# Routing weights carried in the rows of a mixture-of-experts layer

## The chip, the cores and the metric

The kernel runs on one core of a Trainium2 chip. The metric is the device time of one execution in microseconds (us).

## What is computed

Inputs are 32 batches of 64 tokens with 128 features, and a context of the same shape. The first half is gated cross-attention with 16 heads, whose keys are the context and the normalised tokens. The second half is a mixture of experts with 8 experts, two per token, and a capacity of 320 rows per expert and choice:

```
x = x + tanh(g_xattn) * xattn(ctx, layernorm(x), mask)
x = x + tanh(g_ffn) * moe(layernorm(x))

moe: for k in range(2):
    eid, ew = top_k_idx[:, k], top_k_probs[:, k]      # ew sum to 1 over the two choices
    pos = rank of the token among those of the same expert, valid = pos < 320
    disp[eid, pos] = x                                # rows by expert
    y = (silu(disp @ wi_gate) * (disp @ wi_up)) @ wo  # per expert
    out += where(valid, ew * y[eid, pos], 0)
```

The routing weight ew, times tanh(g_ffn), thus multiplies every row that comes back from an expert.

## The kernel before

All work is written out by hand for five engines, which wait for one another's counters (semaphores); no scheduler orders it. There are 8 attention groups of 256 tokens. Each group also carries, two groups behind, the routing of an earlier group: `route` and `place` on VectorE find the two experts of each token and the slot of its row (`slot`), GpSimd counts tokens (`count_tokens`) and scatters the normalised rows with an indirect DMA (`scatter`) into `x_slots` in DRAM. A row of x_slots has 129 numbers: the 128 features and the token's number, by which the result is sent back.

`place` also computes the two weights of each token (`wts_g`), and GpSimd stores them for all tokens in `wts_all` and, for expert 7 alone, in `wts_late`.

Then come the 8 experts, 640 rows each. SP loads the rows of an expert into `xe` (two buffers) when VectorE has read the row numbers of the expert two before (`row_i`, semaphore `rows_done`). TensorE turns the rows (L1064), multiplies in 8 units of 320 columns, and turns the result back into `r_bank` in PSUM. VectorE copies it to `ye` in two pieces of 256 and 384 columns (`copy_rows`, L1401), and GpSimd sends it with indirect DMAs, 5 per expert: to `y_tokens` for experts 0 to 6 (L618), and to `y_late` for expert 7 (L614).

The tail adds everything up in four quarters of 512 tokens. When the rows of expert 6 have landed, SP loads the four quarters of the first choice and ScalarE's queue those of the second (`y_pick`). VectorE computes first choice times weight plus x1 in 16 pieces of 128 columns (L1440); ScalarE multiplies the second choice by its weight (L825); GpSimd adds the two in three quarters (L648) and VectorE in the last (L1445). When the rows of expert 7 have landed, the four quarters of `late` are loaded, two by SP and two by ScalarE's queue (L331); VectorE multiplies them by their weight and adds them (L1455), and SP stores each quarter (L440).

Of the kernel before, what the change touches and what calls it, by code (L numbers as in the profile page):

```python
# [36 lines left out]
ROW = D + 1  # L37
# [11 lines left out]
assert ROWS % P == 0 and CAP <= 512 and NG % 2 == 0  # L49


def flamingo_block(nc, x, ctx_in, mask, g_xattn, g_ffn, g1, b1, g2, b2, Wq, Wkv, Wout,
# [7 lines left out]
    with ExitStack() as ctx:  # L60
# [77 lines left out]
        wts_g = sb("wts_g", [P, TC, TOP_K])  # L138
        wts_all = sb("wts_all", [P, NT, TOP_K])
        wts_late = sb("wts_late", [P, NT, TOP_K])  # L140
        wt_late = sb("wt_late", [P, NT])
        row_i = sb("row_i", [P, 2, SC], U32)

# [89 lines left out]
        gap_done, ratio_done, wts_done = sem("gap_done"), sem("ratio_done"), sem("wts_done")  # L233
        onehot_done, pos_done, counts_step = sem("onehot_done"), sem("pos_done"), sem("counts_step")
        slot_done = sem("slot_done")
        x1_stored, in_x1, wts_kept = [sem("x1_stored0"), sem("x1_stored1")], sem("in_x1"), sem("wts_kept")
# [11 lines left out]
        late_empty, late_sent, late_kept = sem("late_empty"), sem("late_sent"), sem("late_kept")  # L248
        late_in = [sem(f"late_in{r}") for r in range(4)]
        late_weighed = sem("late_weighed")  # L250
        first_part_done, second_part_done = sem("first_part_done"), sem("second_part_done")
        both_done, last_both_done = sem("both_done"), sem("last_both_done")
        final_done, stored = sem("final_done"), sem("stored")

        def apart(eng):


            eng.sem_inc(waits_met, 1)
# [74 lines left out]

        @block.sync
        def _(sp):
# [26 lines left out]
            for n in range(2, 5):  # L362
# [4 lines left out]
                if n == 2:  # L367
                    sp.wait_ge(empty_ready, 2)
# [69 lines left out]
            for r in range(4):  # L438
                sp.wait_ge(final_done, 4 * r + 4)
                sp.dma_start(pairs_of_rows(out_flat[r * 512:(r + 1) * 512, :]), pairs(part[:, 4 * r:4 * r + 4])  # L440
                             ).then_inc(stored, 16)
# [4 lines left out]
        def _(pool):  # L446
# [8 lines left out]
            for s in (wts_kept, late_kept, counts_step, y_copied):  # L455
                pool.sem_inc(s, 1)
# [26 lines left out]
            pool.memset(empty[:, D:ROW], EMPTY).then_inc(empty_ready, 1)  # L483
# [67 lines left out]
            def count_tokens(n):  # L551
                pool.wait_ge(pos_done, n + 1)
                for c in range(TC):
# [99 lines left out]
        def _(act):  # L653
# [167 lines left out]
            act.wait_ge(wts_kept, NG + 1)  # L821
            for r in range(4):
# [334 lines left out]
        def _(dve):  # L1157
# [108 lines left out]
            def route(n):  # L1266
# [16 lines left out]
                dve.wait_ge(late_kept, n + 1)  # L1283
# [5 lines left out]
            PLACE = 9  # L1289
# [192 lines left out]
```

## Time and profile before

| | us |
|---|---|
| median of 3 runs | 418.23 |
| lowest and highest of them | 417.2, 418.42 |
| the profiled execution | 417.49 |
| its span, from the first to the last instruction | 415.7 |
| busy: TensorE | 377.0 (91%) |
| busy: VectorE | 304.6 (73%) |
| busy: ScalarE | 296.2 (71%) |
| busy: GpSimd | 204.2 (49%) |

Busy shares are means over stages that have different limits. PE is TensorE, PEld its weight load, DVE VectorE, ACT ScalarE, POOL GpSimd, SP the engine that only issues transfers; a q behind a name is the queue that it issues them from.

### The profile page before, as it was taken

The numbers are of one execution on the slowest core, as the hardware profiler recorded it, in microseconds if no ns is written. First come the engines' busy times: TensorE is split into PE (matmuls) and PEld (weight loads), VectorE is DVE, ScalarE is ACT, GpSimd is POOL, SyncE is SP. The second block draws the span as 40 slices with busy tenths as digits, with TensorE's granted clock in tenths as the row PEclk, the third lists the DMA queues.
The fourth block names the chain that finished last, engine by engine and source line by source line (L and its number), as shares of the span: only waits on it lengthen the run. The fifth ranks groups of instructions, "written<-read, shape, count | busy, mean of one in ns | idle before, by whom it ended". The sixth has DMA issues, their size and how long they took to land.

```text
span 415.7 us, 8891 instructions
## 1 busy us (share of the span) xinstructions
PE 377.0 (91%) x2830; PEld 346.3 (83%) x2830; DVE 304.6 (73%) x827; ACT 296.2 (71%) x962; POOL 204.2 (49%) x267
## 2 busy tenths in 40 slices
PE   7989899999999999999999999887799999999900
PEld 7977789899899889889889878676699998999900
DVE  2537667778878878888876776868777776777757
ACT  3669888888888888888888867646666666666540
POOL 5435525445674674764772653635103443455471
PEclk9999999999999999999999999996999999999975
DMA  6369000021143142130030030054501111220076
GB/s 188 104 130 154 27 0 2 25 73 45 39 122 96 45 134 75 44 107 13 13 102 14 16 114 2 14 156 149 179 0 48 51 55 51 60 64 27 20 228 203
DMA packets 38581, 31.06 MB, mean 75 GB/s; under 512 B 2952, under 2 KB 34961, under 8 KB 38544
## 3 DMA queue, kind: packets, MB, share of 16 engines
q1 hardware_dynamic: 34304, 24.82, 22.3%
q0 software_dynamic: 2304, 4.20, 3.1%
q10 hardware_dynamic: 1936, 1.58, 1.2%
q8 instruction: 19, 0.31, 0.3%
q14 instruction: 18, 0.15, 0.1%
HBM read 18.51 MB, written 12.62 MB: 75 GB/s over the span
## 4 chain that ended last, share of the span: by engine, by line
PE 72%; DVE 10%; POOL 5%; issue 5%; DMA 4%; ACT 3%; POOLq 0%; DVEq 0%; ACTq 0%; SPq 0%
PE q L837 14%; PE pxb L837 12%; PE sc L928 12%; PE yb L837 11%; PE tr L937 6%; PE sc L837 6%; DMA xe<-x_slots 2%; POOL probs L534 2%; DVE px L1182 2%; DVE part L1440 2%; PE sc L924 2%; PE q L880 1%; DMA y_pick<-y_tokens 1%; PE tr L1064 1%; PE rb L851 1%
## 5 line engine op out<-in xcount | busy, mean ns | idle before, releaser
L706 ACT ACTIVATE probs<-sc,neg_max 128x128 f32<-128x128 f32 x256 | 90.6, 366 | 33.6 <-DVE neg_max L1226 32.0
L534 POOL TENSOR_TENSOR probs<-probs,rsums 128x512 f32<-128x512 f32 x64 | 66.7, 1043 | 50.6 <-DVE rsums L1231 50.5
L618 POOL DMA_INDIRECT y_tokens<-ye,row_i x35 | 37.1, 1060 | 64.0 <-DMA y_tokens<-ye,row_i 23.4
L928 PE MATMUL sc<-XT,q 128*128 128x128 f32 x512 | 67.6, 275 | 0.0
L928 PEld LDWEIGHTS sc<-XT,q 128*128 128x128 f32 x512 | 62.7, 193 | 0.1
L837 PE MATMUL pxb<-probs_t,X 128*128 128x512 f32 x192 | 60.3, 422 | 2.0 <-DVE px L1182 1.9
L1226 DVE TENSOR_REDUCE neg_max<-sc 128x4 f32<-128x512 f32 x64 | 44.2, 691 | 21.8 <-PE sc L928 16.6
L837 PE MATMUL q<-lat_t,A 128*128 128x256 f32 x360 | 57.0, 295 | 1.1 <-DVE lat_t L1182 0.9
L837 PE MATMUL yb<-px,Bw 128*128 128x256 f32 x384 | 56.8, 286 | 0.7 <-ACT yt L723 0.5
L1182 DVE TENSOR_TENSOR probs_t<-tr,probs_t 128x512 fp32r<-128x512 f32 x64 | 43.9, 686 | 12.9 <-ACT probs_t L714 11.7
L706 ACT ACTIVATION_READ_ACCUMULATOR probs<-sc,neg_max 128x1 f32 x256 | 52.1, 204 | 0.0
L802 ACT ACTIVATE silu<-sc 128x320 f32<-128x320 f32 x64 | 28.0, 438 | 33.5 <-PE q L837 33.4
L837 PEld LDWEIGHTS yb<-px,Bw 128*128 128x128 f32 x384 | 50.0, 191 | 1.1 <-issue 0.7
L837 PEld LDWEIGHTS q<-lat_t,A 128*128 128x128 f32 x360 | 46.5, 190 | 1.5 <-DVE lat_t L1182 1.2
L1407 DVE TENSOR_TENSOR hid_full<-silu,q 128x320 f32<-128x320 f32 x64 | 31.2, 487 | 22.3 <-ACT silu L802 22.2
L1182 DVE TENSOR_TENSOR px<-pxb,px 128x512 fp32r<-128x512 f32 x64 | 43.6, 681 | 1.9 <-ACT px L719 1.9
L719 ACT CAST px<-pxb 128x512 fp32r<-128x512 f32 x64 | 38.5, 602 | 5.6 <-PE pxb L837 3.2
L937 PE MATMUL tr<-ident,probs 128*128 128x128 f32 x256 | 39.3, 276 | 3.5 <-POOL probs L534 3.2
L837 PE MATMUL sc<-xe_t,ewt 128*128 128x320 f32 x192 | 41.0, 322 | 0.5 <-DVE xe_t L1182 0.3
L837 PE MATMUL q<-xe_t,ewt 128*128 128x320 f32 x192 | 38.5, 309 | 0.0
L714 ACT CAST probs_t<-tr 128x512 fp32r<-128x512 f32 x64 | 37.9, 593 | 0.7 <-PE tr L937 0.5
L571 POOL DMA_INDIRECT x_slots<-xn,slot x32 | 32.5, 1014 | 11.5 <-issue 7.9
(191 smaller groups left out, 724.9 us busy)
## 6 DMA issues: line engine op xcount, KB each, us to landing
x_slots<-empty SPq DMA_DIRECT2D x1, 2580.0 KB, 16.9
xe<-x_slots SPq DMA_DIRECT2D x8, 322.5 KB, 3.6
y_tokens<-empty SPq DMA_DIRECT2D x2, 1024.0 KB, 6.5
ew_early<-in_L_ffn_wi_gate_dram SPq DMA_DIRECT2D x5, 256.0 KB, 2.9
ew_early<-in_L_ffn_wi_up_dram SPq DMA_DIRECT2D x5, 256.0 KB, 3.3
ew_early<-in_L_ffn_wo_dram SPq DMA_DIRECT2D x5, 256.0 KB, 4.1
tok<-in_ctx_dram SPq DMA_DIRECT2D x8, 128.0 KB
tok<-in_x_dram SPq DMA_DIRECT2D x8, 128.0 KB
```

Source lines behind the costliest of these rows:

```text
L534: pool.tensor_tensor(probs[:, i % 2], probs[:, i % 2], rsums[:, i % 2].unsqueeze(2).broadcast_to((P, PAIRS, P)), ALU.mult).then_inc(norm_d ...
L571: pool.indirect_dma_start(x_slots, bass.IndirectOffsetOnAxis(slot[:, p, i:i + 1], 0), xn[:, p, c], None, bounds_check=SLOTS - 1, oob_is_er ...
L618: pool.indirect_dma_start(y_tokens, bass.IndirectOffsetOnAxis(row_i[:, p, c:c + 1], 0), ye[:, p, c], None, bounds_check=TOP_K * N - 1, oob ...
L706: act.activation(probs[:, r, j], sc_bank[r][:, j * P:(j + 1) * P], ACT.Exp, bias=neg_max[:, r, j:j + 1], accum_out=sums[:, r, j:j + 1]).th ...
L714: act.copy(probs_t[:, i % 2, 0], tr_bank[:]).then_inc(tr_hi, 1)
L719: act.copy(flat(px[:, p, 0, b, 8 * hf:8 * hf + 8]), px_bank[:]).then_inc(px_hi, 1)
L837: mm = pe.matmul(o, w(a), v(b), start=start and t == 0, stop=stop and t == 2, **kw)
L928: mm = pe.matmul(s[:, j], flat(q[:, p, b, h:h + 2]), XT[:, p, b], start=False, stop=j == PAIRS - 1, skip_group_check=True)
L937: mm = pe.transpose(tr_bank[:, j * P:(j + 1) * P], probs[:, i % 2, j], ident[:])
L1182: dve.tensor_tensor(out_lo, full, hi.bitcast(F32), ALU.subtract).then_inc(done, 1)
L1226: dve.tensor_reduce(neg_max[:, i % 2], sc_bank[i % 2][:].rearrange("p (j k) -> p j k", j=PAIRS), AX_X, ALU.max, negate=True).then_inc(max_ ...
L1407: dve.tensor_tensor(hid_full[:, u % 4], silu[:, u % 2], q_bank[u % 2][:, 0:CAP], ALU.mult).then_inc(hid_done, 1)
```

## The change

The weights no longer stay in SBUF until the tail. `place` writes them into two more columns of the normalised rows, so that a row has 131 numbers, and they travel through x_slots. VectorE takes the weight of each row out of xe into `row_w` (for the first 64 partitions that of the first choice, for the others that of the second), and multiplies by it as the rows leave PSUM. The tables wts_g, wts_all, wts_late and wt_late and their semaphores go. The tail adds whole quarters, on VectorE but for late rows of quarter 2, which GpSimd adds and ScalarE's queue stores.

```diff
-ROW = D + 1
+ROW = D + 1 + TOP_K
...
-            pool.memset(empty[:, D:ROW], EMPTY).then_inc(empty_ready, 1)
+            pool.memset(empty[:, D:D + 1], EMPTY).then_inc(empty_ready, 1)
+            pool.memset(empty[:, D + 1:ROW], 0.0).then_inc(empty_ready, 1)
...
                     pool.wait_ge(counts_step, n * TC + c + 2)
-                pool.wait_ge(wts_done, n + 1)
-                apart(pool)
-                pool.tensor_tensor(wts_late[:, bass.ds(n * TC, TC), :], wts_g[:],
-                                   onehot[:, :, E - 1].rearrange("p (c k) -> p c k", k=TOP_K), ALU.mult
-                                   ).then_inc(late_kept, 1)
-                pool.tensor_copy(wts_all[:, bass.ds(n * TC, TC), :], wts_g[:]).then_inc(wts_kept, 1)
...
-            for r in range(3):
-                quarter = slice(4 * r, 4 * r + 4)
-                pool.wait_ge(first_part_done, 4 * r + 4)
-                pool.wait_ge(second_part_done, 4 * r + 4)
-                pool.tensor_tensor(part[:, quarter], part[:, quarter], y_pick[:, 1, quarter], ALU.add
-                                   ).then_inc(both_done, 1)
+            third = slice(8, 12)
+            pool.wait_ge(second_part_done, 3)
+            pool.wait_ge(late_in[2], 16)
+            pool.tensor_tensor(part[:, third], part[:, third], late[:, third], ALU.add).then_inc(third_done, 1)
...
-            act.wait_ge(wts_kept, NG + 1)
-            for r in range(4):
-                act.wait_ge(picked[1][r], 16)
-                for c in range(4 * r, 4 * r + 4):
-                    act.activation(y_pick[:, 1, c], y_pick[:, 1, c], ACT.Copy, scale=wts_all[:, c, 1:2]
-                                   ).then_inc(second_part_done, 1)
             act.wait_ge(late_sent, 16 * SC)
             for r in (1, 3):
                 load_late(act, r)
+            act.wait_ge(third_done, 1)
+            store(act, 2)
...
-                step(dve.scalar_tensor_tensor(moved[:], base_k[:], float(-SLOTS), valid[:], ALU.add, ALU.mult))
+                step(dve.scalar_tensor_tensor(moved[:], base_k[:], float(-SLOTS), valid[:], ALU.add, ALU.mult),
+                     dve.tensor_scalar(xn[:, p, :, D + 1:ROW], wts[:], tanhs[:, 1:2], None, ALU.mult))
                 dve.tensor_scalar(slot[:, p], moved[:], float(SLOTS), None, ALU.add).then_inc(slot_done, 1)
-                dve.wait_ge(wts_kept, n + 1)
-                dve.wait_ge(late_kept, n + 1)
-                dve.tensor_scalar(wts_g[:], wts[:], tanhs[:, 1:2], None, ALU.mult).then_inc(wts_done, 1)
...
                 dve.wait_ge(ye_done, e * 2 + piece + 1)
-                dst = flat(ye[:, p, slice(*BACK[piece])])
-                dve.tensor_copy(dst, r_bank[:, 0:dst.shape[1]]).then_inc(ye_copied, 1)
+                dve.wait_ge(rows_done, e + 1)
+                rows = slice(*BACK[piece])
+                count = BACK[piece][1] - BACK[piece][0]
+                dve.tensor_tensor(ye[:, p, rows], r_bank[:, 0:count * D].rearrange("p (c d) -> p c d", d=D),
+                                  row_w[:, p, rows].unsqueeze(2).broadcast_to((P, count, D)), ALU.mult
+                                  ).then_inc(ye_copied, 1)
...
                     dve.wait_ge(ye_free, e)
+                dve.tensor_copy(row_w[0:S, p], xe[0:S, p, :, D + 1])
+                dve.tensor_copy(row_w[S:P, p], xe[S:P, p, :, D + 2])
...
+            def quarter(r):
+                return slice(4 * r, 4 * r + 4)
+
             dve.wait_ge(in_x1, 16)
...
             for r in range(4):
                 dve.wait_ge(picked[0][r], 16)
-                for c in range(4 * r, 4 * r + 4):
-                    dve.scalar_tensor_tensor(part[:, c], y_pick[:, 0, c], wts_all[:, c, 0:1], x1_all[:, c],
-                                             ALU.mult, ALU.add).then_inc(first_part_done, 1)
...
+                dve.tensor_tensor(part[:, quarter(r)], y_pick[:, 0, quarter(r)], x1_all[:, quarter(r)], ALU.add
+                                  ).then_inc(first_part_done, 1)
+                dve.wait_ge(picked[1][r], 16)
+                dve.wait_ge(first_part_done, r + 1)
+                dve.tensor_tensor(part[:, quarter(r)], part[:, quarter(r)], y_pick[:, 1, quarter(r)], ALU.add
+                                  ).then_inc(second_part_done, 1)
+            dve.wait_ge(second_part_done, 4)
+            for r in LAST_SUMS:
                 dve.wait_ge(late_in[r], 16)
-                for c in range(4 * r, 4 * r + 4):
-                    dve.scalar_tensor_tensor(part[:, c], late[:, c], wt_late[:, c:c + 1], part[:, c],
-                                             ALU.mult, ALU.add).then_inc(final_done, 1)
+                dve.tensor_tensor(part[:, quarter(r)], part[:, quarter(r)], late[:, quarter(r)], ALU.add
+                                  ).then_inc(final_done, 1)
```

`LAST_SUMS` is (0, 1, 3); SP stores these quarters in that order.

The end of VectorE's program, before, from the last expert's row numbers (L1422) and its last rest of the hidden layer (L1182) to the tail:

```order
L1422 CAST row_i<-xe 128x5
L1182 TENSOR_TENSOR hid<-hid_full,hid 128x320
L1401 COPY ye<-rb 128x256
L1401 COPY ye<-rb 128x384
L1436 TENSOR_TENSOR wt_late<-wts_late 128x16
L1440 SCALAR_TENSOR_TENSOR part<-y_pick,wts_all,x_all 128x128 x16
L1445 TENSOR_TENSOR part<-part,y_pick 128x512
L1455 SCALAR_TENSOR_TENSOR part<-late,wt_late,part 128x128 x16
```

And of the change, from the same place:

```order
L1411 COPY row_w<-xe 64x5
L1412 COPY row_w<-xe 64x5
L1414 CAST row_i<-xe 128x5
L1171 TENSOR_TENSOR hid<-hid_full,hid 128x320
L1389 TENSOR_TENSOR ye<-rb,row_w 128x256
L1389 TENSOR_TENSOR ye<-rb,row_w 128x384
...
L1431 TENSOR_TENSOR part<-y_pick,x_all 128x512
L1435 TENSOR_TENSOR part<-part,y_pick 128x512
L1440 TENSOR_TENSOR part<-part,late 128x512 x3
```

Two copies stand ahead of the row numbers, each copy of rows has a second input, and the tail has 8 sums of 512 columns (the pair L1431, L1435 comes four times) and three more, where there were 33 smaller and one of 512.

On VectorE in `place`, the rows that end at the slot numbers, before:

```order
L1312 TENSOR_TENSOR wts<-ratio,wts 128x2
L1314 SCALAR_TENSOR_TENSOR moved<-base_k,valid 128x4
L1315 TENSOR_SCALAR slot<-moved 128x4
L1318 TENSOR_SCALAR wts_g<-wts,tanhs 128x4
L1182 TENSOR_TENSOR ewt<-q,ewt 128x512
```

And of the change:

```order
L1300 TENSOR_TENSOR wts<-ratio,wts 128x2
L1302 SCALAR_TENSOR_TENSOR moved<-base_k,valid 128x4
L1303 TENSOR_SCALAR xn<-wts,tanhs 128x2x2
L1304 TENSOR_SCALAR slot<-moved 128x4
L1171 TENSOR_TENSOR ewt<-q,ewt 128x512
```

The multiplication by tanh(g_ffn) moved from behind the slot numbers to ahead of them.

## Rows read from the trace of the kernel before

**Rows 1.** Windows of attention groups and of two experts: us, busy of each engine

```profile
90.00:268.00 178.00, 173.84 (x1357) 156.69 (x1356) 142.28 (x415) 144.95 (x531) 104.09 (x135) 1.00 0.21 62
...
320.00:344.00 24.00, 24.00 (x171) 23.94 (x171) 18.08 (x44) 15.43 (x41) 11.10 (x11) 1.00 0.18 48
```

**Rows 2.** Chain of waits, then VectorE's timeline in the tail: start, us

```profile
400.89 7.06 DVE part L1440 x12
...
407.97 0.69 DVE L1445 TENSOR_TENSOR part<-part,y_pick 128x512 f32<-128x512 f32 x1
408.82 4.29 DVE L1455 SCALAR_TENSOR_TENSOR part<-late,wt_late,part 128x128 f32<-128x128 f32 x16 [0.16 <-issue]
```

**Rows 3.** Queues and ScalarE in the tail: timeline (start, us), then tiles

```profile
404.83 0.88 SPq L331 DMA_DIRECT2D late<-y_late  x2
...
L331 ACTq DMA_DIRECT2D late<-y_late x2: 458/473/488, 404.8 to 405.3; - x2
...
L825 ACT ACTIVATE y_pick<-y_pick,wts_all x16: 384/386/402, 399.6 to 405.4; 128x128 f32<-128x128 f32 x16
```

**Rows 4.** DMA issues at 404.82, 405.3, 400.86, and stores: size, us to landing

```profile
late<-y_late SPq DMA_DIRECT2D x1, 256.0 KB, 3.5
late<-y_late ACTq DMA_DIRECT2D x1, 256.0 KB, 4.1
...
late<-y_late SPq DMA_DIRECT2D x1, 256.0 KB, 4.7
late<-y_late ACTq DMA_DIRECT2D x1, 256.0 KB, 5.0
...
y_late<-ye,row_i POOLq DMA_INDIRECT x1, 4.0
...
out_dram<-part SPq DMA_DIRECT2D x4, 256.0 KB, 2.1
```

**Rows 5.** Timeline of GpSimd and VectorE in the tail

```profile
400.86 0.98 POOL L614 DMA_INDIRECT y_late<-ye,row_i  x1 [0.30 <-issue]
...
403.89 1.31 POOL L648 TENSOR_TENSOR part<-part,y_pick 128x512 f32<-128x512 f32 x1 [0.76 <-DVE part L1440]
404.01 1.61 DVE L1440 SCALAR_TENSOR_TENSOR part<-y_pick,wts_all,x_all 128x128 f32<-128x128 f32 x2
```

**Rows 6.** Timeline of place in the last two groups, VectorE and GpSimd

```profile
276.65 0.17 DVE L1315 TENSOR_SCALAR slot<-moved 128x4 uint32<-128x4 f32 x1
276.73 0.23 DVE L1318 TENSOR_SCALAR wts_g<-wts,tanhs 128x4 f32<-128x4 f32 x1
...
277.27 0.19 POOL L562 COPY wts_all<-wts_g 128x4 f32<-128x4 f32 x1
277.99 1.00 POOL L571 DMA_INDIRECT x_slots<-xn,slot  x1 [0.53 <-issue]
...
286.55 0.17 DVE L1315 TENSOR_SCALAR slot<-moved 128x4 uint32<-128x4 f32 x1
...
287.58 0.97 POOL L571 DMA_INDIRECT x_slots<-xn,slot  x1 [3.55 <-DVE slot L1315]
```

**Rows 7.** Experts: timeline of row numbers and turns, then landings of xe

```profile
334.61 1.13 POOL L618 DMA_INDIRECT y_tokens<-ye,row_i  x1 [0.30 <-issue]
...
334.80 0.16 DVE L1424 TENSOR_TENSOR row_i<-xe,row_offset 128x5 uint32<-128x5 f32 x1
...
339.26 0.60 PE L1064 MATMUL tr<-ident,xe 128*128 128x128 f32 x4
...
352.04 0.63 PE L1064 MATMUL tr<-ident,xe 128*128 128x128 f32 x4 [0.97 <-DMA xe<-x_slots]
...
DMA to landing us min/median/max: 3.0/3.6/5.2
```

**Rows 8.** VectorE by form, 296 to 396: count, busy us, mean ns, idle

```profile
L1407 DVE TENSOR_TENSOR hid_full<-silu,q 128x320 f32<-128x320 f32 x64 | 31.2, 487 | 22.3 <-ACT silu L802 22.2
...
L1401 DVE COPY ye<-rb 128x384 f32<-128x384 f32 x7 | 3.9, 550 | 0.0
```

More of the change, by code:

```diff
@@ L48 @@
 HEADS_OF_SLOT_LAST = {0: (0, 3), 1: (3, 6), 2: (6, 8), 3: (8, 11), 4: (11, 14), 5: (14, 16)}
-assert ROWS % P == 0 and CAP <= 512 and NG % 2 == 0
+assert ROWS % P == 0 and CAP <= 512 and NG % 2 == 0 and CAP == S * SC
 def flamingo_block(nc, x, ctx_in, mask, g_xattn, g_ffn, g1, b1, g2, b2, Wq, Wkv, Wout,
@@ L137, in flamingo_block @@
         wts = sb("wts", [P, TC, TOP_K])
[L138 to L141, printed above, removed]
         row_i = sb("row_i", [P, 2, SC], U32)
+        row_w = sb("row_w", [P, 2, SC])
         with ExitStack() as second:
@@ L332, in load_late, with store @@
                           ).then_inc(late_in[r], 16)
+        LAST_SUMS = (0, 1, 3)
+        def store(eng, r):
+            eng.dma_start(pairs_of_rows(out_flat[r * 512:(r + 1) * 512, :]), pairs(part[:, 4 * r:4 * r + 4])
+                          ).then_inc(stored, 16)
         @block.sync
@@ L367, in _ @@
                 if n == 2:
-                    sp.wait_ge(empty_ready, 2)
+                    sp.wait_ge(empty_ready, 3)
                     sp.dma_start(x_slots.rearrange("(c p) d -> p c d", p=P),
@@ L437, in _ @@
                 load_late(sp, r)
-            for r in range(4):
-                sp.wait_ge(final_done, 4 * r + 4)
-                sp.dma_start(pairs_of_rows(out_flat[r * 512:(r + 1) * 512, :]), pairs(part[:, 4 * r:4 * r + 4])
-                             ).then_inc(stored, 16)
+            for done, r in enumerate(LAST_SUMS):
+                sp.wait_ge(final_done, done + 1)
+                store(sp, r)
             sp.wait_ge(stored, 64)
@@ L451, in const @@
                 count[0] += 1
-            for s in (wts_kept, late_kept, counts_step, y_copied):
+            for s in (counts_step, y_copied):
                 pool.sem_inc(s, 1)
@@ L820, in _ @@
             pick(act, 1)
-            act.wait_ge(wts_kept, NG + 1)
-            for r in range(4):
-                act.wait_ge(picked[1][r], 16)
-                for c in range(4 * r, 4 * r + 4):
-                    act.activation(y_pick[:, 1, c], y_pick[:, 1, c], ACT.Copy, scale=wts_all[:, c, 1:2]
-                                   ).then_inc(second_part_done, 1)
             act.wait_ge(late_sent, 16 * SC)
@@ L1287, in route @@
                 assert done[0] == ROUTE
-            PLACE = 9
+            PLACE = 10
             def place(n, p):
@@ L1430, in _ @@
             copy_rows(E - 1, 1, 1)
+            def quarter(r):
+                return slice(4 * r, 4 * r + 4)
             dve.wait_ge(in_x1, 16)
-            dve.wait_ge(wts_kept, NG + 1)
-            dve.wait_ge(late_kept, NG + 1)
-            dve.tensor_tensor(wt_late[:], wts_late[:, :, 0], wts_late[:, :, 1], ALU.add).then_inc(late_weighed, 1)
             for r in range(4):
                 dve.wait_ge(picked[0][r], 16)
-                for c in range(4 * r, 4 * r + 4):
-                    dve.scalar_tensor_tensor(part[:, c], y_pick[:, 0, c], wts_all[:, c, 0:1], x1_all[:, c],
-                                             ALU.mult, ALU.add).then_inc(first_part_done, 1)
-            dve.wait_ge(first_part_done, NT)
-            dve.wait_ge(second_part_done, NT)
-            quarter = slice(NT - 4, NT)
-            dve.tensor_tensor(part[:, quarter], part[:, quarter], y_pick[:, 1, quarter], ALU.add
-                              ).then_inc(last_both_done, 1)
-            dve.wait_ge(late_weighed, 1)
-            for r in range(4):
-                if r < 3:
-                    dve.wait_ge(both_done, r + 1)
-                else:
-                    dve.wait_ge(last_both_done, 1)
+                dve.tensor_tensor(part[:, quarter(r)], y_pick[:, 0, quarter(r)], x1_all[:, quarter(r)], ALU.add
[6 more added lines that the diff above has]
+            for r in LAST_SUMS:
                 dve.wait_ge(late_in[r], 16)
-                for c in range(4 * r, 4 * r + 4):
-                    dve.scalar_tensor_tensor(part[:, c], late[:, c], wt_late[:, c:c + 1], part[:, c],
-                                             ALU.mult, ALU.add).then_inc(final_done, 1)
+                dve.tensor_tensor(part[:, quarter(r)], part[:, quarter(r)], late[:, quarter(r)], ALU.add
+                                  ).then_inc(final_done, 1)
 _INS = ['x', 'ctx_1024', 'mask_BxS2_bk0', 'g_xattn', 'g_ffn', 'L0_xattn_g1', 'L0_xattn_b1', 'L0_xattn_g2',
```

11 lines of the change are left out of this document (4 added, 7 removed).

## The prediction

> **What bounds the kernel now.** I read the windows by stage first, to see which engine fills which stage. In the attention groups TensorE works 173.84 of 178 us, and in two whole experts 24.00 of 24.00 [rows 1]. What the change does on VectorE, ScalarE and GpSimd in those stages costs time only where TensorE would come to wait for it. The chain of waits shows where TensorE no longer decides: behind the loads of y_pick come twelve VectorE sums of L1440 (7.06 us from 400.89), and the timeline of VectorE carries on with one whole-quarter sum of 0.69 us and sixteen sums with late rows, 408.82 to 413.11 [rows 2]. The span ends at 415.7, 2.59 us behind that last sum. So the last 15 us, but for the last store, are a VectorE chain, and that is where the change takes work away. The question is what stands right behind that chain. The queues' rows answer it: the loads of late are started at 404.83 on SP and 404.8 on ScalarE's queue, once the scatters to y_late have landed, and the second ones at about 405.27 and 405.3 [rows 3]. From issue to landing they took 3.5 and 4.1 us, and 4.7 and 5.0 us [rows 4]. Late rows of quarters 0 to 3 were thus there at 408.33, 408.94, 409.97 and 410.3. VectorE was ready for them at 408.7. So what stands 2.8 us ahead of the chain's end (410.3 against 413.11) is the last late load, and it can't come sooner by this change.
>
> **The tail, step by step.** Removed: 16 sums of L1440, three GpSimd sums, 16 weightings on ScalarE, one sum over wts_late, and 16 sums of L1455. Added: eleven plain sums of 512 elements on VectorE and one on GpSimd; VectorE's one of that size took 0.69 us [rows 2]. Eight of them belong to the picks. ScalarE's last weighting began at 405.4 and lasts 0.39, and it does four per quarter, so the last pick had landed by 404.2 [rows 3]; two sums behind it end before 405.8. So picks are done over 2 us before the first late row (408.33), and the pick part of the chain costs nothing any more; if it were half as fast it would still be hidden.
>
> What decides now is late. VectorE adds quarter 0 from 408.4 to 409.1 and quarter 1 to 409.8. GpSimd adds quarter 2 as it lands, 409.97, plus the 1.31 us that such a sum took there [rows 5]: 411.3, and ScalarE's queue stores it. VectorE's quarter 3 is there at 410.3, in the middle of GpSimd's sum. That matters: from 404.01 on two VectorE sums took 1.61 us together, where 16 of the same size follow each other at 0.27 in L1455 (4.29/16), and a GpSimd sum ran from 403.89 to 405.20 [rows 2, 5]. The stalled one waited for GpSimd, about 1.0 us, till some 0.2 us ahead of GpSimd's end. So quarter 3 waits to 411.15 and ends at 411.85. With the same 2.59 us behind it the span ends at 414.45. The two last stores now start 0.5 us apart, while before they came 1.07 us apart (four sums of L1455), each 256 KB and 2.1 us to landing [rows 4]; I add 0.25 for the overlap: 414.7, which is 1.0 us off. Bounds: if VectorE isn't held (late rows in another order, or VectorE first), GpSimd's 411.3 is last and 1.8 us come off; if the stores get fully in each other's way, 0.7.
>
> The page "SBUF — State Buffer" of the Trainium skill, section "SBUF: two separate sides", has a rule for this: VectorE and GpSimd share a pair of ports that is locked for a whole instruction, when VectorE has two inputs in SBUF or runs in a two-port mode, and whichever starts first has it. By it quarter 3 waits to 411.3 rather than 411.15 and the span ends 0.15 later. The row of the stalled sum agrees with it.
>
> **Weights in the rows.** Each row of x_slots grows from 129 to 131 numbers, 1.6%: the transfer of a whole expert took 3.6 us in the middle case [rows 7], so at most 0.06 us more. Where TensorE turns the next expert's rows (339.26) the load had been started at about 335.0, behind row_i (334.80 + 0.16), so it landed at 338.6, 0.7 us early. In one of the experts it was late by 0.97 us (352.04), with a load of 5.2 us [rows 7]. The two copies into row_w stand ahead of row_i. Small instructions without a wait between them follow each other at 0.08 us (slot at 276.65, wts_g at 276.73) [rows 6], so row_i comes 0.16 us later: the normal experts keep 0.5 us, the late one gets 0.2 us worse if it comes again. For hid_full of the next expert the 0.16 us are hidden by VectorE's own idle time, 22.3 us over 64 [rows 8], 0.35 each.
>
> Weighting where rows leave PSUM: a copy of 384 columns took 550 ns; a sum from PSUM and SBUF of 320 columns 487 ns [rows 8]. From 320 to the 512 columns of the sum in the tail it is 204 ns more, 1.06 per column, so 64 columns more are 0.07: 0.55 us, so the multiplication costs as much as the copy. Above: had it been as dear as 512 columns (0.69 in SBUF) it would be 0.14 more per expert, also hidden. In the last expert there is no cover: the 0.16 us reach the scatter to y_late, 0.1 us.
>
> **The scatters to y_late.** VectorE's sums of picks are now 0.69 long instead of 0.27, and they fall on GpSimd's last two scatters (the last at 400.86, 0.98 us) [rows 5]. Each could wait for one such sum: 0 to 1.4 us. But the last scatter took 4.0 us to land [rows 4], and the others queue behind the picks, so I take 0.1.
>
> **Place.** Weights are now written between moved and slot. The writer needs 0.23 us as wts_g did, so slot is 0.15 us later. Where GpSimd waits for it this counts. After the last group it does: slot at 286.55, scatter at 287.58 [rows 6], then the loads and expert 0. In the group before, GpSimd had wts_late and wts_all between; the latter at 277.27 to 277.46 and the scatter at 277.99. Without them the scatter comes 0.86 after slot's end, as in the last group (286.72 to 287.58): slot ends at 276.97, scatter at 277.83, 0.16 earlier, which goes on to the last group. Together 0; one more place in group 7 waits for slot, so I take 0.1 in sum, between -0.2 and 0.5. In the other groups GpSimd loses two small instructions, which cover nothing: TensorE is full there [rows 1]. The memset more at the start lies ahead of work that waits for input.
>
> **Sum.** 417.49 (profiled: span 415.7 and 1.79 around it) - 1.0 + 0.1 (last copies) + 0.1 (scatters) + 0.1 (place) = 416.8. That is 0.7 less. The median of the runs shown, 418.23, is 0.74 above the profiled run, which lies within the three (417.2 to 418.42). From the median I would get 417.5; I forecast the middle, 417.1. Own range 416.5 to 417.8.
>
> **Rivals.**
> (1) Quarter 3 isn't held: 1.8 off in place of 1.0. For it: quarter 3's load was the slowest at 5.0 us and could as well be the faster one. Against: GpSimd starts 0.3 us ahead. Time: 417.49 - 1.8 + 0.3, half the shift up, 416.3. Chance 0.30.
> (2) The scatters to y_late are held by the longer VectorE sums, twice 0.69: late loads, and all behind, 1.4 later. 417.1 + 1.3 = 418.4, no change. The rows that speak against it are those of short overlaps: a GpSimd scatter with row_i within it took 1.13 us against 0.98 [rows 5, 7]. Chance 0.15.
> (3) Slower: the copies into row_w are held by GpSimd's scatter, which is under way in every expert as row_i comes (334.61 to 335.74) [rows 7]. They would start 0.94 us later; the next load would land at 339.6 + 0.1, 0.45 after TensorE wants it; hid_full comes 0.6 us late beyond its idle time. At 0.5 us in each of five experts, and 0.9 in the last, 417.1 + 3.4 = 420.5; it decides from 0.4 us per copy, where the 0.7 us of room are gone. Against it: row_i itself took 0.16 us inside the same scatter. Chance 0.12.
> By the rule of the Trainium skill cited above, the scatter would keep a two-port copy out for its whole length; what comes of it is rival 3.
> (4) The late load of one expert (0.97 us) is chance: it vanishes (416.1) or comes twice (418.1). Chance 0.06.
> Forecast: 0.37.
>
> **How the numbers follow.** About 0.3% (1.25 us) is what a measurement of this kernel can tell from no change. Faster by more: 0.85 of rival 1, a fifth of the forecast, half of rival 4: 0.37. Slower by more: rival 3 (0.12), and 0.05 of rival 2 and the forecast, where the upper bounds of place and of the scatters come together and the median sits high: 0.17. Within: 0.46. The range leaves out rival 3 and the far ends of rival 1: 415.6 to 418.8.
>
> **What would show it.** The profile after should have its first late sum at about 408.4 into the same stage, VectorE idle ahead of it; the third quarter on GpSimd about 1.3 us; quarter 3 with a duration near 1.5 us (held) or 0.69 (rival 1). Late loads should be issued within 0.2 us of where they were, counted from the last row scattered to y_tokens; 1 us or more means rival 2. Copies into row_w over 0.3 us mean rival 3. ye at 0.55 us for 384 columns, TensorE full in the experts. I am wrong if late loads are much quicker or slower when VectorE is quiet, or if TensorE shows new waits.

## The result, and the profile after

| | before | after |
|---|---|---|
| median of 20 runs each, us | 417.48 | 419.1 |
| lowest and highest | 416.0, 419.41 | 417.93, 421.33 |
| ratio, 95% interval | | 1.0039 (1.0023 to 1.0055) |
| profiled execution, us | 417.49 | 420.29 |
| its span, us | 415.7 | 418.5 |

The change makes the kernel slower by 0.39% (0.23 to 0.55%), some 1.6 us. The forecast was 417.1 us, 0.7 us faster, with a range of 415.6 to 418.8. Most of the steps that it costed are seen in the trace as costed; what made the time is a step that it never looked at.

TensorE in the stages that it fills, by windows (us from the span's start, length, busy us and count of TensorE, its weight load, VectorE, ScalarE and GpSimd, granted clock, DMA share, GB/s), after:

```profile
90.00:268.00 178.00, 173.29 (x1358) 156.51 (x1356) 141.92 (x415) 145.44 (x532) 101.72 (x121) 1.00 0.21 62
...
320.00:344.00 24.00, 24.00 (x171) 23.96 (x170) 18.91 (x49) 15.19 (x40) 10.53 (x10) 1.00 0.17 48
```

Against [rows 1] nothing has moved: full in the experts, 173.3 of 178 us in the attention groups. VectorE's operations that the change added or altered there, by form:

```profile
L1389 DVE TENSOR_TENSOR ye<-rb,row_w 128x384 f32<-128x384 f32 x7 | 3.8, 550 | 0.0
...
L1412 DVE COPY row_w<-xe 64x5 f32<-64x5 f32 x8 | 1.4, 169 | 0.1
L1411 DVE COPY row_w<-xe 64x5 f32<-64x5 f32 x8 | 1.2, 155 | 0.0
```

The weighting takes 550 ns where the copy took 550 [rows 8]. A copy into row_w takes 155 or 169 ns (153 to 171 over all of them), although in seven of the eight experts both copies fall inside a scatter of GpSimd (the copy at 336.51, for example, inside the one from 336.33 to 337.45). So none of them waits for a scatter.

The tail by the timelines of the engines (start, us). SP, the issues of late rows and of stores:

```profile
405.95 0.88 SPq L326 DMA_DIRECT2D late<-y_late  x2
...
412.85 0.37 SPq L332 DMA_DIRECT2D out_dram<-part  x1
```

VectorE, the last sum of picks and the three sums with late rows, then GpSimd's sum:

```profile
406.22 0.69 DVE L1435 TENSOR_TENSOR part<-part,y_pick 128x512 f32<-128x512 f32 x1
409.43 1.29 DVE L1440 TENSOR_TENSOR part<-part,late 128x512 f32<-128x512 f32 x2 [2.52 <-DMA late<-y_late]
411.37 1.46 DVE L1440 TENSOR_TENSOR part<-part,late 128x512 f32<-128x512 f32 x1 [0.64 <-DMA late<-y_late]
...
411.02 1.26 POOL L642 TENSOR_TENSOR part<-part,late 128x512 f32<-128x512 f32 x1 [7.79 <-DMA late<-y_late]
```

Counted from the issue of the late loads (404.83 before, 405.95 after) the last VectorE sum ends at 6.88 us (412.83), where before it was 8.28 (413.11, [rows 2, 3]). So the chain that the change shortens is 1.4 us shorter. But the program doesn't end with it. Behind the kernel's own instructions each engine has one more instruction, called DRAIN, of line L60. VectorE's and GpSimd's, by their line (duration in ns, then start), followed by what SP, which closes the program, waited for there:

```profile
L60 POOLq DRAIN  x1: 7268/7268/7268, 411.0 to 411.0; - x1
L60 DVEq DRAIN  x1: 1497/1497/1497, 411.4 to 411.4; - x1
...
SPq L60 <- PEq L60: 3.0, 1, 3.0
SPq L60 <- DMA out_dram<-part: 2.0, 1, 2.0
```

GpSimd's row and SP's two, of the kernel before:

```profile
L60 POOLq DRAIN  x1: 7315/7315/7315, 405.9 to 405.9; - x1
...
SPq L60 <- DMA out_dram<-part: 1.8, 1, 1.8
SPq L60 <- PEq L60: 0.2, 1, 0.2
```

GpSimd's DRAIN starts with its last sum and lasts 7.3 us. Before, the sum began at 405.96 and took 1.30, so the DRAIN ended at 413.2, 6.0 behind it, while the last store was still on its way (it landed 0.2 us ahead of the common end at 415.5). After, the last sum of GpSimd is one with late rows; it ends at 412.28, the DRAIN at 418.3, again 6.0 behind. All stores have landed at 415.3, and for 3.0 us the program waits for nothing but GpSimd. The row names PEq, but TensorE's DRAIN had ended at 397.2 and ScalarE's and VectorE's at 412.9 (VectorE's less than 0.1 us behind its last sum); GpSimd's alone ends where the wait does. A wait of 0.2 us is left in this row even in the kernels where GpSimd's DRAIN is long over.

The 2.8 us between the two profiled spans therefore split like this: 0.8 up to the issue of the picks (395.79 and 396.61), 0.3 from there to the issue of the late rows (9.04 and 9.34), -1.1 from there to the last landed store (10.5 and 9.35), +2.8 behind it (0.4 and 3.2). The first of them is chance, as far as the experiments tell (below); the rest comes to +2.0 us, where the medians give 1.6 (1.0 to 2.3 by the interval).

### The profile page after: what moved, and what is told of

The parts are those of the page before. It is cut to its first block, busy times and chain, and to the rows that moved or that the text cites. A ratio compares the mean times of both kernels' runs of the same rounds, so it can differ in the third digit from the quotient of the medians.

```text
span 418.5 us, 8829 instructions
## 1 busy us (share of the span) xinstructions
PE 376.3 (90%) x2830; PEld 346.3 (83%) x2830; DVE 302.2 (72%) x820; ACT 291.5 (70%) x946; POOL 200.0 (48%) x250
## 4 chain that ended last, share of the span: by engine, by line
PE 73%; DVE 8%; DMA 5%; POOL 5%; issue 4%; ACT 3%; SPq 1%; ACTq 0%; POOLq 0%; DVEq 0%
PE q L826 14%; PE pxb L826 13%; PE yb L826 12%; PE sc L917 11%; PE sc L826 7%; PE tr L926 6%; POOL probs L535 2%; DVE px L1171 2%; PE sc L913 2%; DMA wkv_sb<-in_L_xattn_Wkv_dram 1%; DMA late<-y_late 1%; PE rb L1117 1%; PE tr L1053 1%; DMA xe<-x_slots 1%; PE rb L840 1%
## 5 line engine op out<-in xcount | busy, mean ns | idle before, releaser
L1215 DVE TENSOR_REDUCE neg_max<-sc 128x4 f32<-128x512 f32 x64 | 44.2, 691 | 21.9 <-PE sc L917 15.9
```

Of the source, the lines that this page charges most:

```text
L1215: dve.tensor_reduce(neg_max[:, i % 2], sc_bank[i % 2][:].rearrange("p (j k) -> p j k", j=PAIRS), AX_X, ALU.max, negate=True).then_inc(max_ ...
```

## The experiments

**Theory A**: GpSimd's last DRAIN ends 6 us behind GpSimd's last work, and the change moved that work to where it decides the program's end. Rivals: the 3 us are those of the last stores or of something else at the end, or it is the weights in the rows that cost the time. The column "picks to end" is the length of the span from the issue of the picks on; it leaves out the part in which runs differ by chance (the picks were issued anywhere between 394.40 and 398.36).

| kernel | ratio to before (95%) | by ratio, us | picks to end, us | against before |
|---|---|---|---|---|
| before | 1 | | 19.9 | |
| after | 1.0039 (1.0023 to 1.0055) | +1.6 | 21.9 | +2.0 |
| e1 third on VectorE | 0.9967 (0.9943 to 0.9991) | -1.4 | 18.3 | -1.6 |
| e2 before, late memset | 1.0007 (0.9982 to 1.0033) | +0.3 | 20.2 | +0.3 |
| e3 tail only | 1.0056 (1.0037 to 1.0075) | +2.3 | 21.3 | +1.3 |
| e4 tail only, on VectorE | 0.9963 (0.9939 to 0.9987) | -1.5 | 17.8 | -2.1 |
| e5 sums behind scatters | 0.997 (0.995 to 0.999) | -1.3 | 18.2 | -1.7 |
| e6 first quarter on GpSimd | 0.9995 (0.9971 to 1.0019) | -0.2 | 20.1 | +0.2 |
| e7 weights in rows only | 0.9984 (0.9958 to 1.001) | -0.7 | 19.5 | -0.4 |
| e8 GpSimd only waits | 1.0016 (0.9995 to 1.0037) | +0.7 | 20.0 | +0.1 |
| e9 rows taken earlier | 0.9963 (0.994 to 0.9986) | -1.5 | 18.4 | -1.6 |
| e10 long rows, copied | 0.9974 (0.9948 to 1.0001) | -1.1 | 18.2 | -1.8 |
| e11 tail only, shifted | 0.9974 (0.9945 to 1.0004) | -1.1 | 18.0 | -1.9 |

The two columns of differences agree within 1 us in every line. They differ most for e3, where 0.4 us more of the time lies outside the span (418.42 less 416.2, where the kernel before has 417.49 less 415.7). The picks were issued at 396.6 on average in the seven kernels with weighted rows and at 396.5 in the other six, so nothing points to the change as the cause of the 0.8 us between the two profiles up to that point.

**e1, the third quarter's late sum on VectorE.** The kernel after, but GpSimd has no sum left, and SP stores all four quarters.

```diff
-        LAST_SUMS = (0, 1, 3)
+        LAST_SUMS = (0, 1, 2, 3)
...
-            third = slice(8, 12)
-            pool.wait_ge(second_part_done, 3)
-            pool.wait_ge(late_in[2], 16)
-            pool.tensor_tensor(part[:, third], part[:, third], late[:, third], ALU.add).then_inc(third_done, 1)
...
-            act.wait_ge(third_done, 1)
-            store(act, 2)
```

> The changed kernel with one part undone: late rows of quarter 2 are added by VectorE (four late sums there, in order, all four stored by SP), so GpSimd's last instruction is again its last scatter to y_late. Theory A (the end of the program waits for GpSimd's drain, which took 7.27 us from the start of GpSimd's last sum and ended 3 us behind the landing of the last store): the drain now starts with the last scatter, near 402, and ends well before the last store lands; the time behind that landing shrinks from 3.3 to about 0.4 us, the span by 2.5 to 3.0 us, and against the kernel before the ratio is 0.996 to 0.999. Theory B (the weights in the rows cost the time upstream, 0.8 us and more ahead of the picks, and the tail's end is a chance of the profiled execution): the ratio stays at 1.003 to 1.005.

Measured: 416.68 us where before took 417.64 beside it, ratio 0.9967. SP's issue of the late loads, VectorE's four late sums, GpSimd's DRAIN, and SP's wait for the engines:

```profile
404.33 0.87 SPq L326 DMA_DIRECT2D late<-y_late  x2
...
407.57 1.29 DVE L1433 TENSOR_TENSOR part<-part,late 128x512 f32<-128x512 f32 x2 [2.49 <-DMA late<-y_late]
409.12 1.29 DVE L1433 TENSOR_TENSOR part<-part,late 128x512 f32<-128x512 f32 x2 [0.26 <-DMA late<-y_late]
...
L60 POOLq DRAIN  x1: 9710/9710/9710, 397.7 to 397.7; - x1
...
SPq L60 <- PEq L60: 0.2, 1, 0.2
```

GpSimd's last work is now its last scatter, which ends at 401.43; the DRAIN ends at 407.4, again 6.0 behind, and hidden. One sum of 1.3 us moved from an engine with nothing else to do to the one that has the chain takes some 3 us off (1.0039 to 0.9967). Between the two profiles it is 3.6 from the picks on (21.9 to 18.3): 2.8 of them are the wait for GpSimd, the rest is a last store that lands sooner. VectorE has room for it: its four sums follow the landings, and the last ends 6.08 us behind the late issue (404.33), sooner than the 6.88 of the kernel after, as none of them is held by GpSimd.

**e2, before with one tiny memset late on GpSimd.** It tests the cause alone: the change isn't in it.

```diff
+            pool.wait_ge(late_in[2], 16)
+            pool.memset(minus_half[:, 0:1], -0.5)
```

> The kernel before with one thing added: behind its three sums GpSimd waits for late rows of quarter 2 and then sets one column of a table that nobody reads any more. No other engine waits for it. Theory A: GpSimd's drain then starts near 410.0 and ends near 417.3, so the span grows by 1.5 to 2.0 us (ratio 1.004 to 1.005), though the instruction itself takes 0.1 us. If the drain depends on the size of the last instruction, it is shorter than 7.3 us and the ratio stays nearer 1.000. Theory B: no change, 0.999 to 1.001.

Measured: 1.0007. GpSimd's timeline, its DRAIN, and SP's wait:

```profile
411.76 0.10 POOL L651 MEMSET minus_half<- 128x1 f32 x1 [2.47 <-DMA late<-y_late]
...
L60 POOLq DRAIN  x1: 6077/6077/6077, 411.7 to 411.7; - x1
...
SPq L60 <- PEq L60: 0.8, 1, 0.8
```

The time doesn't settle it: 1.0007 (0.9982 to 1.0033) is also what the rival expected (theory B above, by which the cost is that of the weights in the rows, and this kernel has none). The row does: an operation of 0.10 us exposes 0.6 us of waiting (0.8 where 0.2 were). The size was expected at 1.5 to 2.0, and that was a miss. The expectation took the whole 7.3 us for the DRAIN's own. This row mends that: 7.3 is the last sum of 1.3 plus 6.0, and with a memset of 0.10 in it the DRAIN lasts 6.08. It ends 10.9 us behind the late issue (406.93), where the last store of before had landed at 10.5.

**e8, GpSimd only waits.** e1, and GpSimd waits at its end for the third quarter's late rows, with no work behind the wait.

```diff
+            pool.wait_ge(late_in[2], 16)
+            apart(pool)
```

(`apart` only counts a semaphore of GpSimd itself.)

> The version with all late sums on VectorE, and GpSimd, behind its last scatter, waits for late rows of quarter 2 and counts a semaphore up, without any work of its own. If the 6.0 us run from the end of GpSimd's last piece of work (a scatter that ends near 401.5), they are over by 408 and the ratio stays at 0.9967. If the drain takes its 6.0 us from when GpSimd's queue comes to it, it runs from about 409.5 to 415.5 while the last store lands at 412.8: 2.5 to 3 us longer, ratio 1.002 to 1.004.

```profile
L60 POOLq DRAIN  x1: 5952/5952/5952, 408.3 to 408.3; - x1
...
SPq L60 <- PEq L60: 2.3, 1, 2.3
```

With no work at all behind the wait it is still 5.95 us, and SP waits 2.3: 1.0016 against e1's 0.9967, 2.0 us where 2.5 to 3 were expected. So the 6.0 us aren't the tail of some work. Nor is it the store on ScalarE's queue that the kernel after has: here SP issues all four. Here they run from the moment when GpSimd's queue reaches the DRAIN with all work done, and a mere wait for late data is enough to make it the end of the program.

**e6, the first quarter on GpSimd.** As the kernel after, but GpSimd adds the quarter whose late rows come first.

```diff
-        LAST_SUMS = (0, 1, 3)
+        LAST_SUMS = (1, 2, 3)
...
-            third = slice(8, 12)
-            pool.wait_ge(second_part_done, 3)
-            pool.wait_ge(late_in[2], 16)
+            third = slice(0, 4)
+            pool.wait_ge(second_part_done, 1)
+            pool.wait_ge(late_in[0], 16)
...
-            store(act, 2)
+            store(act, 0)
```

> The changed kernel with the first quarter's late rows on GpSimd in place of the third's (VectorE adds quarters 1, 2, 3; ScalarE's queue stores quarter 0). By the rule that GpSimd's drain ends 6.0 us behind the end of its last instruction, GpSimd's sum moves 1.5 us ahead with the landing of its load, so the drain ends about 1.5 us earlier, near 10.9 us behind the issue of the late loads (12.3 in the changed kernel), still behind the last store's landing (about 8.5 to 9.3). Ratio 0.999 to 1.001, between that of the changed kernel (1.0039) and that of the version with all late sums on VectorE (0.9967). If another cause makes the end late, it stays at 1.004.

```profile
407.73 0.87 SPq L326 DMA_DIRECT2D late<-y_late  x2
...
411.03 1.26 POOL L642 TENSOR_TENSOR part<-part,late 128x512 f32<-128x512 f32 x1 [6.23 <-DMA late<-y_late]
...
SPq L60 <- PEq L60: 1.5, 1, 1.5
```

Counted from the late issue (407.73), the sum starts at 3.3 us where in the kernel after it started at 5.07. The exposed wait falls from 3.0 to 1.5, and the ratio from 1.0039 to 0.9995. The price follows the place of GpSimd's last work, as theory A has it.

**e3 and e4, the tail alone.** The kernel before with the tail of the change (whole quarters, plain sums); rows of 129 numbers and plain copies out of PSUM, so that the routing weights are left out of the result. e3 leaves the third quarter to GpSimd as the change does, e4 gives it to VectorE as e1 does; between them lies the edit shown under e1.

```diff
-                for c in range(4 * r, 4 * r + 4):
-                    dve.scalar_tensor_tensor(part[:, c], late[:, c], wt_late[:, c:c + 1], part[:, c],
-                                             ALU.mult, ALU.add).then_inc(final_done, 1)
+                dve.tensor_tensor(part[:, quarter(r)], part[:, quarter(r)], late[:, quarter(r)], ALU.add
+                                  ).then_inc(final_done, 1)
```

> The kernel before with the tail of the changed one (whole quarters, third quarter's late rows on GpSimd and stored by ScalarE's queue); rows stay at 129 numbers, the weight tables are still made but the weighting is left out. Theory A: the stores land 1.0 to 1.5 us earlier than before, but GpSimd's drain holds the end, so the ratio is 1.003 to 1.005. Theory B: the tail alone gains, 0.996 to 0.998, and all the loss is in the weights in the rows.

> As the tail alone (weighting left out, rows of 129 numbers), with the third quarter's late rows added by VectorE and stored by SP. Theory A: no drain at the end, ratio 0.995 to 0.998. The difference to the first of these four is the cost of the weights in the rows: 0.1 to 0.4 us if my steps for it hold, 1 us or more by theory B.

Of e3:

```profile
SPq L60 <- PEq L60: 3.0, 1, 3.0
```

1.0056 (a little above the 1.003 to 1.005 expected) and 0.9963: the tail alone is as slow as the whole change, and with GpSimd out of it as quick as e1. The same 3.0 us is exposed as in the kernel after.

**e7, weights in the rows only.** The other half: the upstream part of the change with the tail of before, so that the weights are applied twice. The upstream edits of the change are all there, shown above from ROW on; wts_g and its tables stay.

```diff
-ROW = D + 1
+ROW = D + 1 + TOP_K
...
+        row_w = sb("row_w", [P, 2, SC])
...
+                dve.tensor_copy(row_w[0:S, p], xe[0:S, p, :, D + 1])
+                dve.tensor_copy(row_w[S:P, p], xe[S:P, p, :, D + 2])
```

> The kernel before with the upstream part of the change alone: rows of 131 numbers, the weights written in place, taken out into row_w, and multiplied as rows leave PSUM; the tail and its tables are those of before, so the weights are applied twice. GpSimd's last sum is where it was. My steps for this part give 0.1 to 0.4 us (ratio 1.000 to 1.001); if the 0.8 us by which the changed kernel was late at its picks in the profile are its work, 1.002.

```profile
SPq L60 <- PEq L60: 0.2, 1, 0.2
```

0.9984 (0.9958 to 1.001; expected 1.000 to 1.001), SP's wait for the engines back at 0.2 us. The upstream part costs nothing that shows in the time. e1 against e4, which differ in that part alone, say the same: 0.9967 and 0.9963.

**e5, sums of picks behind the scatters.** e1, in which VectorE starts adding picks only when GpSimd has issued its last scatter, to see whether the longer sums hold the scatters and so the late loads (rival 2).

```diff
+            pool.memset(minus_half[:, 0:1], -0.5).then_inc(all_issued, 1)
...
+            dve.wait_ge(all_issued, 1)
```

> The version with all late sums on VectorE, and VectorE's eight sums of picks wait until GpSimd has issued its last scatter to y_late (a one-column memset behind it on GpSimd gives the signal). If those sums hold the scatters (the last two took 1.30 and 1.09 us beside them against 0.97 alone), all five now take 0.97 to 0.98 us, the loads of late are issued 0.3 to 0.5 us earlier counted from the issue of the picks, and the ratio to the kernel before falls from 0.9967 to 0.995 to 0.996. The rival: the last scatter lands when the picks' transfers have passed, so earlier issue gives nothing, 0.9967 again; or the picks' sums now end behind the landing of late rows of quarter 0, which would cost up to 0.5 us.

The last two scatters, in the kernel after and then in e5:

```profile
400.43 1.31 POOL L609 DMA_INDIRECT y_late<-ye,row_i  x1 [0.30 <-issue]
402.05 1.18 POOL L609 DMA_INDIRECT y_late<-ye,row_i  x1 [0.30 <-issue]
```

```profile
401.90 0.97 POOL L610 DMA_INDIRECT y_late<-ye,row_i  x1 [0.30 <-issue]
403.18 0.97 POOL L610 DMA_INDIRECT y_late<-ye,row_i  x1 [0.30 <-issue]
```

In the kernel after they are held, by 0.34 and 0.21 us, and it costs nothing that can be measured (ratio 0.997, as the rival of that expectation had it): with nothing held (e5) the late loads are issued 9.32 us behind the picks, with the scatters held 9.34 (after) and 9.42 (e1). e4 has 1.18 and 1.44 us and the shortest stretch of all, 8.93.

**e9, e10 and e11, the 0.3 us ahead of the late loads.** In all seven kernels with weighted rows the stretch from the issue of the picks to that of the late rows is 9.32 to 9.42 us (e9 included); in the four of before, e2, e3 and e4 it was 8.93 to 9.11. In the last expert the changed kernels have the two copies into row_w right ahead of its last rest of the hidden layer. In the kernel after:

```profile
394.41 0.15 DVE L1411 COPY row_w<-xe 64x5 f32<-64x5 f32 x1
394.58 0.17 DVE L1412 COPY row_w<-xe 64x5 f32<-64x5 f32 x1
394.76 0.17 DVE L1414 CAST row_i<-xe 128x5 uint32<-128x5 f32 x1
394.84 0.48 DVE L1171 TENSOR_TENSOR hid<-hid_full,hid 128x320 fp32r<-128x320 f32 x1
```

e9 is e1 with these copies one unit earlier in the last expert:

```diff
+                    if e == E - 1 and u == 6:
+                        take_rows(e, p)
...
-                dve.tensor_copy(row_w[0:S, p], xe[0:S, p, :, D + 1])
-                dve.tensor_copy(row_w[S:P, p], xe[S:P, p, :, D + 2])
...
+                if e < E - 1:
+                    take_rows(e, p)
```

(`take_rows` holds the two copies and that of the row numbers. They read `xe` in SBUF, and u counts the units of 320 columns; the text below, which calls them copies out of PSUM and the units row transposes, has both wrong.)

> The kernel of e1 with one edit: in the last expert the copies of the routing weights out of PSUM, and that of the row numbers, are taken after the seventh unit of its row transposes instead of after the eighth, so they no longer stand between the last transposed rows and the last product. Theory A (the 0.3 us that the changed kernels take longer from the issue of the picks to that of the late quarter is these copies, ahead of the last expert's rows): picks' issue to late issue falls from 9.3 or 9.4 us to 9.0 or 9.1, GpSimd's last DRAIN stays hidden (end of it at least 2 us before the last store lands), ratio to the kernel before 0.996, where e1 had 0.9967. Rival: the copies are hidden by the picks' own transfers, and the stretch stays at 9.3 or more; ratio 0.997. Either difference is within what the front of the program varies by chance (4 us between runs in when the picks are issued), so the stretch in the profile decides, and not the ratio.

SP's issues in e9:

```profile
395.84 1.91 SPq L322 DMA_DIRECT2D y_pick<-y_tokens  x4
405.21 0.88 SPq L326 DMA_DIRECT2D late<-y_late  x2
```

9.37 us: no shorter, although the first scatter to y_late now starts 0.20 us ahead of the picks' issue, as in before (395.63 against 395.79), and no longer 0.01. Theory A of that expectation, that the copies are the 0.3 us, has fallen. Of its rival only the number fits (9.3 or more); that the picks' transfers hide the copies isn't shown. Two more kernels ask what is left. e10 is e1 with plain copies out of PSUM and no row_w (weights left out, rows still 131 long):

```diff
-                dve.tensor_tensor(ye[:, p, rows], r_bank[:, 0:count * D].rearrange("p (c d) -> p c d", d=D),
-                                  row_w[:, p, rows].unsqueeze(2).broadcast_to((P, count, D)), ALU.mult
-                                  ).then_inc(ye_copied, 1)
+                dst = flat(ye[:, p, slice(*BACK[piece])])
+                dve.tensor_copy(dst, r_bank[:, 0:dst.shape[1]]).then_inc(ye_copied, 1)
...
-                dve.tensor_copy(row_w[0:S, p], xe[0:S, p, :, D + 1])
-                dve.tensor_copy(row_w[S:P, p], xe[S:P, p, :, D + 2])
```

> The kernel of e1 without row_w: rows of 131 numbers still travel through x_slots, but the rows are copied out of PSUM as before, so the routing weights are left out of the result. Seven kernels with the weights in the rows took 9.32 to 9.42 us from the issue of the picks to that of the late quarter, four without them 8.93 to 9.11, and taking the copies of row_w out of the last expert's way did not change it. If the copies and the multiplication are the cause in some other way, this stretch falls to 9.0 or 9.1; if the rows' length or what it moves in DRAM is the cause, it stays at 9.3 or more. Ratio to the kernel before 0.996 in either case.

e11 is e4 with an unused tensor behind x_slots (weights left out):

```diff
+        spare = nc.dram_tensor("spare", (SLOTS, 2), F32).ap()
```

> The kernel of e4 (rows of 129 numbers, no multiplication, the tail's sums on VectorE, weights left out) with one unused tensor of 5120 x 2 numbers declared behind x_slots in DRAM. If it is only the place of y_tokens and y_late in DRAM that costs 0.3 us, picks' issue to late issue rises from 8.93 to 9.2 or more; if it is the rows themselves, or if an unused tensor takes no room, it stays at 8.9 to 9.1. Ratio to the kernel before 0.996 in either case.

SP's issues in e10, then in e11:

```profile
397.85 1.91 SPq L322 DMA_DIRECT2D y_pick<-y_tokens  x4
406.97 0.87 SPq L326 DMA_DIRECT2D late<-y_late  x2
```

```profile
396.47 1.91 SPq L327 DMA_DIRECT2D y_pick<-y_tokens  x4
405.59 0.87 SPq L331 DMA_DIRECT2D late<-y_late  x2
```

9.12 us in both. That e11 stays there says nothing on the place in DRAM, unless the unused tensor does take room. e10 has the long rows and not the stretch, so as far as one profile of each kernel tells, the 0.2 to 0.3 us go with row_w and the multiplication, and neither with the rows' length nor with where the copies stand in the last expert. The evidence is thin: the two groups lie 0.2 us apart (9.12 and 9.32), and within them the kernels differ by 0.1 and 0.2. By which way it comes isn't shown. The DMA engines are busy for about 0.8 of this stretch (0.82 from 397 to 402 us, 0.75 from 402 to 406, in the kernel after).

## Why the prediction was wrong

**What bounds the kernel: right as far as it goes.** TensorE up to the last expert, then a chain of VectorE. Where it asked what stands right behind that chain it looked at the late loads alone. On the other branch to the end, GpSimd's, it had no row.

**The tail's work: right.** Picks were to be added before 405.8 with room to spare; they were, with 2.52 us of idle time ahead of the first late row. Quarter 3 was to be held by GpSimd's sum to 0.2 us ahead of that sum's end and to end 7.02 us behind the late issue. It took 1.46 us where a sum takes 0.69, so it was held to 412.14, 0.14 ahead of GpSimd's end (412.28), and ended at 6.88. With the stores, 1.0 us less was forecast up to the end; up to the last landed store it was 1.1 less. On how long a sum is held, the Trainium skill, page "SBUF — State Buffer", section "SBUF: two separate sides", has the shared ports locked for the whole instruction, which gives 0.15 us later, 412.97; the row of 412.83 agrees with it but for 0.14 us, as the stalled row of before did but for 0.2.

**The end: the step that failed.** "With the same 2.59 us behind it the span ends at 414.45." The 2.59 us, from the last sum to the end of the span, were read as the time of a store and a fixed rest, and taken over unchanged. They were the larger of two branches: the last store's landing at 415.3, and GpSimd's DRAIN, which ended at 413.2 with 2.1 us to spare. The change gives GpSimd a sum that ends 5.0 us later than its last one did (407.26 and 412.28), uses up the 2.1, and ends 3.0 behind the stores. The rows of before held all that was needed: the DRAIN of 7315 ns that began with a sum of 1.30 us, so 6.0 us from its end. Put into the prediction's own working, GpSimd's late sum ends at 411.3, the DRAIN at 417.3, the span 0.2 later at 417.5: 1.8 us above 415.7 in place of 1.0 below. So the term of -1.0 in its sum should have been +1.8. With its other terms (+0.3) that is 2.1 us slower, 419.6 for the profiled 417.49, where 2.0 were found between the two profiles and 1.6 between the medians.

**The terms of +0.1.** Place: as predicted, slot 0.86 us ahead of its scatter in the last two groups; what it costs can't be told from the 4 us of chance in the front. Scatters: they are held, by 0.2 to 0.3 us each, and e5 finds no cost. The last copies: 0.1 forecast and 0.3 seen up to the late issue, but in e9 the copies stand elsewhere and the time stays, so the term had the wrong cause; what brings it stays open. The loads of xe took 3.5 us in the middle case against 3.6 [rows 7].

**The rivals.** Rival 1 (quarter 3 not held) didn't come: 1.46 us. Rival 2 (late loads later by 1.4): the mechanism is there, the delay isn't, by e5. Rival 3 (copies held by scatters): the copies took 153 to 171 ns, so it is out. The rule of the Trainium skill that the prediction names beside this rival, a lock for the whole length of the scatter, is not what these rows show: not only the copies but also the sum of the row numbers, which reads two tables in SBUF, took its usual 0.17 us inside a scatter that had started first (at 336.87, inside 336.33 to 337.45). The measurement decides. Rival 4: the late load of one expert was absent, as TensorE's turn shows, which has no wait ahead of it where [rows 7] had 0.97 us:

```profile
352.78 0.63 PE L1053 MATMUL tr<-ident,xe 128*128 128x128 f32 x4
```

The gain of 1.0 us is there and was used up. At TensorE's turns of the eight experts' rows the kernel after is behind by 0.67 us at expert 0 (298.62 against 297.95), by 1.73 at expert 4 (340.99 against 339.26), and by 0.74 at expert 5 (352.78 against 352.04), where the wait is missing. The 1.1 us in between were lost in expert 0, which took 7.7 us from its turn to the next where before took 6.6. TensorE's granted clock from 298 to 303 us, after and then before:

```profile
298.00:303.00 5.00, 4.38 (x23) 4.41 (x24) 1.21 (x3) 0.75 (x2) 0.00 (x0) 0.66 0.63 197
```

```profile
298.00:303.00 5.00, 4.54 (x32) 4.07 (x33) 1.80 (x5) 1.98 (x5) 0.00 (x0) 1.00 0.52 177
```

At a granted clock of 0.66 of full speed it did 23 products in those 5 us, at 1.00 it did 32. The change alone doesn't bring it: e1, with the same instructions up to the tail, had 1.00 there. Kernels with the same front issued their picks at 396.61 (after), 394.91 (e1), 398.08 (e5), 398.36 (e6) and 394.40 (e8), so the time up to the picks moves by 4 us among kernels that are the same up to there.

None of the rivals let the program end by another branch than VectorE's sums and the stores. The slower ones, 2 and 3, both lay ahead of the late loads, where at most the 0.3 us above were lost.

## What to carry to other kernels

The end of a program is the latest of several branches: the last store, and the close of every engine. Before a piece of work is moved to an idle engine near the end, read how long that engine's close takes behind its last work and how much of it is hidden. Here a sum of 1.3 us cost 3 us more on idle GpSimd than on busy VectorE. A fixed rest between the last instruction and the end, taken from the profile of before, holds only while the same branch ends last.

The best version here is e1, 416.68 us where before took 417.64 (0.9967, 0.9943 to 0.9991): the change as it is, with GpSimd done after its scatters. e9 measures the same (0.9963, 0.994 to 0.9986).

## What the runs showed of the hardware

- GpSimd's closing DRAIN ended about 6.0 us (5.9 to 6.1) behind its last work in the profiles of all thirteen kernels, whatever that work was: a sum of 1.30 us (7315 ns in all), a memset of 0.10 (6077), a scatter (9710 in e1, begun while scatters were still under way), or only a wait (5952). VectorE's ended less than 0.1 us behind its last sum in the kernel after.
- A scatter of GpSimd under whose start a VectorE sum of 512 columns with two inputs in SBUF was running took 1.1 to 1.5 us instead of 0.97. It was longer by what was left of the sum, less 0.12 or 0.13 us: in the kernel after 0.34 where 0.47 was left and 0.21 where 0.33 was left, in e4 0.46 where 0.59 was left.
- Under a scatter that had started first, copies of 64x5 numbers and sums of row numbers on VectorE weren't held (153 to 171 ns). A VectorE sum of 512 columns under a GpSimd sum was (1.46 us instead of 0.69).
- A multiplication by a broadcast weight as rows leave PSUM took as long as the plain copy, 550 ns for 384 columns.
